# Four heads' value products issued together, one a column quarter, and a transposed division by the softmax sums

**Trace summary.** One profiled execution on the slowest core, in us unless ns is written; L12 is line 12 of the kernel. 1 busy time (PEld: TensorE's weight loads), 2 busy tenths in 40 slices (PEclk: granted clock), 3 DMA queues, 4 the chain that ended last, 5 costly groups with the idle time before them and its releaser, 6 DMA issues.

```text
span 663.2 us, 13070 instructions
## 1 busy us (share of the span) xinstructions
PE 557.4 (84%) x4066; PEld 340.6 (51%) x4066; DVE 469.2 (71%) x1298; ACT 371.4 (56%) x991; POOL 268.3 (40%) x256
## 2 busy tenths in 40 slices
PE   1344765689999999999999999999999999886874
PEld 0113442455467545764676457645774476434434
DVE  3798685588479857985699569956995688459233
ACT  1236941693679357935794578457854785442422
POOL 1367263733743374236523653255334631001010
PEclk9965897799999999999999999999999999999997
DMA  8332300000000000000000000000000000000000
GB/s 315 141 134 86 113 1 8 1 10 10 2 9 3 17 0 5 3 16 0 0 8 8 8 0 8 8 8 0 8 8 2 1 10 10 1 2 2 9 1 9
DMA packets 6667, 16.38 MB, mean 25 GB/s; under 512 B 865, under 2 KB 4193, under 8 KB 5857
## 3 DMA queue, kind: packets, MB, share of 16 engines
q1 hardware_dynamic: 5184, 11.73, 5.0%
q10 hardware_dynamic: 1440, 4.08, 1.7%
HBM read 14.77 MB, written 1.05 MB: 24 GB/s over the span
## 4 chain that ended last, share of the span: by engine, by line
PE 54%; DVE 14%; POOL 13%; issue 12%; ACT 5%; DMA 1%; POOLq 0%; SPq 0%; DVEq 0%; ACTq 0%
PE PS L584 8%; PE PS L450 7%; PE PS L404 7%; PE PS L438 4%; PE PS L617 4%; POOL rot_b L1052 4%; DVE xnm L760 3%; POOL qs L316 3%; PE PS L532 3%; POOL rot L1054 3%; PE PS L569 3%; PE PS L461 3%; POOL ffw L1077 2%; PE PS L430 2%; PE PS L625 2%
## 5 line engine op out<-in xcount | busy, mean ns | idle before, releaser
L992 ACT ACTIVATE ffw<-PS 128x512 f32<-128x512 f32 x128 | 73.4, 596 | 93.4 <-PE PS L584 50.9
L778 DVE RECIPROCAL ffw<-PS 128x256 f32<-128x256 f32 x32 | 56.2, 1758 | 97.7 <-PE PS L591 97.6
L1067 POOL TENSOR_TENSOR ex<-ex,rinv 128x512 f32<-128x512 f32 x64 | 66.2, 1039 | 130.8 <-DVE rinv L708 130.8
L584 PE MATMUL PS<-ffw,vaug 128*32 128x256 f32 x512 | 105.7, 385 | 0.9 <-ACT ffw L992 0.9
L404 PE MATMUL PS<-wqkv,xnT 128*128 128x512 f16 x288 | 77.5, 416 | 33.7 <-DVE wqkv L835 24.7
L960 ACT ACTIVATE ex<-sm,nmax 128x128 f32<-128x128 f32 x256 | 99.8, 399 | 0.3 <-DVE nmax L702 0.2
L760 DVE TENSOR_REDUCE xnm<-PS 128x2 f32<-128x512 f32 x128 | 82.7, 682 | 5.6 <-PE PS L532 5.4
L1052 POOL TENSOR_TENSOR rot_b<-rot_b,rowb 128x512 f32<-128x512 f32 x40 | 55.5, 1387 | 54.1 <-DVE rot_b L684 53.8
L404 PEld LDWEIGHTS PS<-wqkv,xnT 128*128 128x128 f16 x288 | 28.0, 104 | 71.3 <-issue 35.0
L702 DVE CUSTOM_DVE_ANT_0 sm<-PS,k 128x128 f32<-128x128 f32 x256 | 57.9, 285 | 7.1 <-PE PS L430 5.8
L1077 POOL TENSOR_TENSOR ffw<-ffw 128x256 f32<-128x256 f32 x32 | 23.3, 728 | 94.8 <-DVE ffw L778 94.8
(11 more groups left out here) (125 smaller groups left out, 994.6 us busy)
## 6 DMA issues: line engine op xcount, KB each, us to landing
ffw<-in_w_qkv SPq DMA_DIRECT2D x6, 512.0 KB, 12.7
ffw<-in_w_o SPq DMA_DIRECT2D x2, 1024.0 KB, 6.1
rowb<-in_rows ACTq DMA_DIRECT2D x1, 1088.0 KB, 9.6
...
```

What stands on the lines that cost most here:

```text
L584: last = mm(Bk[hg % 2][32 * j:32 * j + 32, 0:T], vaug[:, m, h, :], xpT[:, h % 2, m, :], start=(m == 0), stop=(m == TB - 1))
L992: a.activation(ffw[:, 0, 512 * (h % 2):512 * (h % 2) + 512], Bk[2 + h % 2], ACT.Exp, scale=-1.0).then_inc(sg["xexp"], 1)
L1067: g_.tensor_tensor(ex[:, g % 2], ex[:, g % 2], r, ALU.mult).then_inc(sg["normed"], 1)
```

**Timings so far.**

- Time, median of 3 (lowest to highest): 670.07 us (665.29 to 670.4)
- Span of the profiled execution: 663.2 us
- TensorE (PE) busy: 557.4 us, 84%
- TensorE weight loads (PEld): 340.6 us, 51%
- VectorE (DVE) busy: 469.2 us, 71%
- ScalarE (ACT) busy: 371.4 us, 56%
- GpSimd (POOL) busy: 268.3 us, 40%
- TensorE, 0 to 80 us: 33.84 of 80 us, granted clock 0.81
- TensorE, 80 to 130 us: 29.52 of 50 us, granted clock 0.88
- TensorE, 440 to 520 us: 78.20 of 80 us, granted clock 1.00
- TensorE, 600 to 630 us: 22.80 of 30 us, granted clock 0.94
- TensorE, 630 to 663 us: 21.03 of 33 us, granted clock 0.84

**Reference program.**

```python
def xattn(x, c, attn_mask, wq, bq, wk, bk, wv, bv, wo, bo):   # x, c: (8, 128, 256)
    q = einsum('oi,bit->bot', wq, x) + bq[None, :, None]      # k, v from c in the same way
    ...                                                       # split to (b, 16, 256, 8); rope on q, k
    scores = einsum('bhqc,bhkc->bhqk', q, k) / sqrt(8)
    scores = where(attn_mask == 0, -10000.0, scores)
    p_attn = softmax(scores, axis=-1)
    out = einsum('bhqk,bhkc->bhqc', p_attn, v)
    out = out.transpose(0, 1, 3, 2).reshape(b, 128, 256)
    return einsum('oi,bit->bot', wo, out) + bo[None, :, None]
```

**Modification.** A value step now waits for the exponentials of four heads and issues their 16 records together, going through the four quarters for one half of the keys and then for the other. The exponentials get four buffers in place of two, used again for each group of four. The result of four heads is copied, transposed by TensorE so that positions lie on partitions, and VectorE takes reciprocals of 128 x 8 sums and multiplies the 128 x 64 values by them. The normalised values of all heads, 128 channels side by side, are transposed back, copied, and the output product is one matmul of full depth; its weights are no longer padded. The matmul with `selsum`, the large reciprocals and GpSimd's multiplication are gone. The lists of steps are laid anew for every round, and the second round and the one behind the loop, which used the loop's list before, have lists of their own. A few waits on loads are added where the new first list needs them.

```diff
...
-S.qkv1 C.exp0 C.exp1 S.qkv2 S.rope1 S.keep_x C.transposed0 C.transposed1 S.rope2 S.qkv3 C.pv0 C.exp2 C.transposed2
...
+K.ln_stats S.keep_x S.qkv1 C.exp S.qkv2 S.bias1 S.bias2 S.low1 S.rope1 C.transposed C.exp1 C.exp2 C.transposed1
...
-        xpT = ffw[:, 0, 0:1024].rearrange("p (n m t) -> p n m t", n=2, m=TB)
-        oraw = ffw[:, 0, 1024:2048].rearrange("p (g t) -> p g t", g=XG)
-        bcs = ffw[:, 2, 0:512].rearrange("p (n t) -> p n t", n=2)
+        xpT = ffw[:, 0, :].rearrange("p (n m t) -> p n m t", n=XJ, m=TB)
+        oraw = ffw[:, 2, 0:512].rearrange("p (n t) -> p n t", n=2)
+        onat = ffw[:, 2, 1792:2048].rearrange("p (m c) -> p m c", m=TB)
+        oc = oraw[:, 0, :]
+        oinv = sb("oinv", [P, 2, TB, XJ])
...
         def rounds(eng, steps):
 
-            run(steps, steps_of("SKQ"), S=1, K=0, Q=2)
+            run(steps, SECOND, S=1, K=0, Q=2)
...
-            run(steps, steps_of("SKCF"), S=B - 1, K=B - 2, C=B - 3, F=B - 3)
+            run(steps, NEXT, S=B - 1, K=B - 2, C=B - 3, F=B - 3)
...
-            def c_pv(b, h):
-
-                hg, j = h // XJ, h % XJ
-                wait(pe, "xexp", b, h + 1)
-                if j == 0 and hg >= 2:
-                    wait(pe, "bc", b, hg - 1)
+            def c_pv(b, hg):
+
+                wait(pe, "xexp", b, XJ * (hg + 1))
+                if hg >= 2:
+                    wait(pe, "onorm", b, hg - 1)
                 for m in range(TB):
-                    last = mm(Bk[hg % 2][32 * j:32 * j + 32, 0:T], vaug[:, m, h, :], xpT[:, h % 2, m, :],
-                              start=(m == 0), stop=(m == TB - 1))
+                    for j in range(XJ):
+                        last = mm(Bk[hg % 2][32 * j:32 * j + 32, 0:T], vaug[:, m, hg * XJ + j, :], xpT[:, j, m, :],
+                                  start=(m == 0), stop=(m == TB - 1))
                 last.then_inc(sg["xpv"], 1)
 
-            def c_sums(b, hg):
+            def c_turn(b, hg):
 
                 wait(pe, "oraw", b, hg + 1)
-                mm(Bk[hg % 2][:, T:2 * T], c("selsum"), oraw[:, hg, :], start=True, stop=True).then_inc(sg["bc_ps"], 1)
+                for m in range(TB):
+                    last = nc.tensor.transpose(Bk[hg % 2][:, T + m * P:T + (m + 1) * P], oraw[:, hg % 2, m * P:(m + 1) * P], ident)
+                last.then_inc(sg["turn_ps"], 1)
+
+            def c_back(b, _):
+
+                wait(pe, "onorm", b, XG)
+                for m in range(TB):
+                    last = nc.tensor.transpose(Bk[0][:, m * P:(m + 1) * P], onat[:, m, :], ident)
+                last.then_inc(sg["back_ps"], 1)
 
             def c_wo(b, _):
-                wait(pe, "onorm", b, XG)
-                for hg in range(XG):
-                    last = mm(Bk[0][:, 0:T], xwo_sb[:, hg, :], oraw[:, hg, :], start=(hg == 0), stop=(hg == XG - 1))
-                last.then_inc(sg["wo_ps"], 1)
+                wait(pe, "oc", b, 1)
+                mm(Bk[1][:, 0:T], xwo_sb[:], oc, start=True, stop=True).then_inc(sg["wo_ps"], 1)
 
 
...
-            def c_recip(b, hg):
-                wait(dve, "bc_ps", b, hg + 1)
-                if hg >= 2:
-                    wait(dve, "onorm", b, hg - 1)
-                v.reciprocal(bcs[:, hg % 2, :], Bk[hg % 2][:, T:2 * T]).then_inc(sg["bc"], 1)
+            def c_norm(b, hg):
+                wait(dve, "turn_ps", b, hg + 1)
+                turned_o = Bk[hg % 2][:, T:2 * T].rearrange("p (m j r) -> p m j r", m=TB, r=32)
+                v.reciprocal(oinv[:, hg % 2], turned_o[:, :, :, XC]).then_inc(sg["inv"], 1)
+                wait(dve, "inv", b, hg + 1)
+                v.tensor_tensor(onat[:, :, hg * 32:hg * 32 + 32].rearrange("p m (j c) -> p m j c", c=XC), turned_o[:, :, :, 0:XC],
+                                oinv[:, hg % 2].rearrange("p m (j o) -> p m j o", o=1).to_broadcast([P, TB, XJ, XC]),
+                                ALU.mult).then_inc(sg["onorm"], 1)
 
             def c_x2_out(b, _):
                 wait(dve, "wo_ps", b, 1)
                 wait(dve, "x1r", b, 1)
-                v.tensor_tensor(x2[:], Bk[0][:, 0:T], x1r[:], ALU.add).then_inc(sg["x2"], 1)
+                v.tensor_tensor(x2[:], Bk[1][:, 0:T], x1r[:], ALU.add).then_inc(sg["x2"], 1)
 
 
...
             def c_exp(b, h):
                 wait(act, "st_ps", b, h + 1)
-                if h >= 2:
-                    wait(act, "xpv", b, h - 1)
-                a.activation(ffw[:, 0, 512 * (h % 2):512 * (h % 2) + 512], Bk[2 + h % 2], ACT.Exp, scale=-1.0).then_inc(sg["xexp"], 1)
+                wait(act, "xpv", b, h // XJ)
+                a.activation(xpT[:, h % XJ].rearrange("p m t -> p (m t)"), Bk[2 + h % 2], ACT.Exp, scale=-1.0).then_inc(sg["xexp"], 1)
 
             def c_out(b, hg):
-                wait(act, "xpv", b, XJ * (hg + 1))
-                a.copy(oraw[:, hg, :], Bk[hg % 2][:, 0:T]).then_inc(sg["oraw"], 1)
+                wait(act, "xpv", b, hg + 1)
+                if hg >= 2:
+                    wait(act, "turn_ps", b, hg - 1)
+                a.copy(oraw[:, hg % 2, :], Bk[hg % 2][:, 0:T]).then_inc(sg["oraw"], 1)
+
+            def c_o_out(b, _):
+                wait(act, "back_ps", b, 1)
+                a.copy(oc, Bk[0][:, 0:T]).then_inc(sg["oc"], 1)
 
 
...
-            def c_scale(b, hg):
-                wait(pool, "bc", b, hg + 1)
-                g_.tensor_tensor(oraw[:, hg, :], oraw[:, hg, :], bcs[:, hg % 2, :], ALU.mult).then_inc(sg["onorm"], 1)
-
```

More of the change, by code:

```diff
@@ L39 @@
 for _n, _w in (("ident", P), ("causal", P), ("cos", HD), ("sin", HD), ("xk_cos", T), ("xk_sin", T),
-               ("xq_cos", T), ("xq_sin", T), ("kcol", 1), ("selsum", P)):
+               ("xq_cos", T), ("xq_sin", T), ("kcol", 1)):
     C32[_n] = (_at, _at + _w)
@@ L63 @@
     ln2=3, rstd2=1, xn2=1, xproj=3, xr_mul=4, xr_sum=2, xr_hi=2, xr_lo=2, xv=1, sel_ps=4, kst=2, qst=2, kz=4,
-    nat_ps=16, xmax=16, mt=1, mt_ps=1, mrow=1, qaug=1, st_ps=16, xexp=16, xpv=16, oraw=4, bc_ps=4, bc=4, onorm=4,
+    nat_ps=16, xmax=16, mt=1, mt_ps=1, mrow=1, qaug=1, st_ps=16, xexp=16, xpv=4, oraw=4, turn_ps=4, inv=4, onorm=4, back_ps=1, oc=1,
     wo_ps=1, x1r=1, x2=1)
@@ new lines @@
+S.rope2 S.qkv3 C.transposed2 C.exp3 C.transposed3 S.transpose C.exp4 S.low2 S.high1 C.transposed4 S.v_out C.pv S.rope3
+S.bias3 C.transposed5 C.exp5 C.out C.exp6 C.norm C.exp7 S.rope4 S.qkv4 C.transposed6 S.high2 C.transposed7 C.turn
+S.transpose1 C.transposed8 C.pv1 C.exp8 C.exp9 Q.ln_stats C.out1 C.transposed9 S.transpose2 C.transposed10 S.qkv5
+S.mask C.transposed11 C.exp10 C.exp11 C.norm1 S.transpose3 C.norm2 Q.ln_apply S.mask1 S.scores S.high3 C.transposed12
+C.exp12 K.ln_apply C.norm3 C.pv2 C.exp13 C.transposed13 C.out2 C.turn1 S.low3 C.exp14 S.mask2 C.transposed14 C.exp15
@@ new lines @@
+S.scores1 C.transposed15 S.exp S.scores2 C.out3 C.turn2 S.transpose4 C.pv3 C.turn3 S.high4 S.bias4 C.back C.x2_out
+S.low4 S.recip C.o_out S.scores3 C.wo S.exp1 S.scores4 S.transpose5 F.ln_stats K.proj_k S.mask3 S.recip1 K.v_out
+K.proj_v S.transpose_p F.ln_apply S.copy_p K.proj_q S.exp2 K.rope_k S.exp3 F.transpose_x S.recip2 K.rope_q
+S.transpose_p1 S.scores5 S.pv K.spread S.copy_p1 K.spread1 S.copy_p2 K.spread2 S.transpose_p2 F.low_x F.up_gate F.tanh
+F.up_gate1 S.mask4 S.exp4 F.tanh1 S.pv1 K.spread3 S.o_out F.high S.scores6 K.zero_k S.recip3 F.up_gate2 K.scores
@@ new lines @@
+S.transpose_p3 S.copy_p3 F.act S.exp5 S.mask5 F.act1 S.scores7 Q.transpose_x F.tanh2 F.high1 K.scores1 F.tanh3
+K.scores2 S.o_out1 F.up_gate3 S.mask6 S.low_o K.max F.low S.pv2 S.recip4 S.pv3 K.max1 S.transpose_p4 Q.qkv S.recip5
+K.scores3 S.exp6 K.max2 Q.low_xn S.wo S.transpose_p5 K.scores4 F.high2 F.down K.keep F.act2 K.scores5 S.mask7 S.pv4
+S.pv5 F.act3 S.copy_p4 F.high3 F.low1 F.low2 S.recip6 S.transpose_p6 S.copy_p5 S.exp7 F.low3 K.max3 S.o_out2 S.copy_p6
+K.scores6 K.scores7 K.scores8 S.low_o1 K.scores9 S.copy_p7 Q.rope F.out S.wo1 S.recip7 K.max4 K.max5 S.transpose_p7
@@ L97 @@
+K.scores10 K.max6 K.scores11 K.max7 K.max8 K.scores12 S.low_o2 K.max9 S.pv6 K.max10 Q.high S.pv7 K.scores13 S.wo2
+K.max11 K.max12 S.low_o3 K.scores14 K.max13 K.scores15 S.o_out3 K.max14 K.max15 S.wo3 K.max_transpose K.max_pack
+S.x1_out Q.low K.add_max Q.bias
 """
@@ L107 @@
 BODY = [parsed(word) for word in ORDER.split()]
-def steps_of(chains):
-    return [step for step in BODY if step[0] in chains]
-FIRST = [parsed(word) for word in """
-S.transpose_x S.ln_stats S.bias0 S.bias1 S.ln_apply S.low_xn S.qkv0 W.high_w0 W.low_w0 W.turn0 S.rope0 S.high0
-W.tables W.high_w1 W.low_w1 W.high_w2 S.low0 S.low1 S.qkv1 S.qkv2 S.keep_x W.low_w2 W.turn1 S.rope1 W.high_w3
-S.transpose0 S.transpose1 S.v_out W.low_w3 W.turn2 W.high_w4 S.rope2 S.bias2 W.low_w4 S.bias3 W.turn3 W.high_w5 S.qkv3
@@ L120 @@
[L120 to L128, removed]
+SECOND = [parsed(word) for word in """
+S.keep_x K.ln_stats S.v_out S.rope1 S.qkv1 S.rope2 K.ln_apply S.qkv2 S.transpose S.bias1 S.qkv3 Q.ln_stats S.low1
@@ new lines @@
```

(89 more changed lines are left out.)

**Predicted.** TensorE was taken to set the pace from about 200 to 520 us; 46 us gained there plus 10 at the ends gave 670 - 56 = 614. Predicted 613 us, 8 times in 10 between 594 and 636.

**After the run.** Faster: a run takes 12.1% less time than it did.

The changed kernel takes 587.99 us (median of 4 runs, 586.73 to 589.14) against 668.87 us before: a ratio of 0.879, 95% interval 0.876 to 0.882. The profiled executions span 586.2 and 663.2 us: the one of the kernel before is the fastest of its four runs, so the spans differ by 77.0 us where the medians differ by 80.9.

A forecast was written before the change was run, and what follows sets the result against it.

The forecast's parts named there:

- the loop and the round behind it: Full stage, about 200 to 520 us: about three quarters of up to 77 us shed by TensorE, 80% gained: 46 us.
- all ends of the program: Ends of the program, where chains of latency count: another 10 us, partly from the 1.76 us reciprocals that vanish there.
- The price of a group of four: Value products: four quarters together take 1.0 to 2.0 us, estimated 1.4; 45 us in place of 105.7, 60 off.
- surcharge of 0.4 us for weight loads: Value products: a group estimated at 1.4 us, where 1.0 would be free, as sixteen weight loads must also pass.
- The other TensorE savings: Sums product becomes small transposes, eight pairs turn back, output product shrinks from eight records to two: together about 17 us off.
- 80% of TensorE's savings: Full stage: 80% gained, as products await four exponentials, the four buffers aren't doubled and other engines close in: 46 us.
- The closing stages: End of the program: no price of their own, only part of the 10 us for the ends.
- The latency of the division: Ends of the program: the 1.76 us reciprocals vanish from the latency chains, part of the 10 us there.
- The opening stages: Start of the program: no price of their own, only part of the 10 us for the ends.
- new lists only as a danger: Whole kernel: near 678 us if quarters share one stream, groups starve TensorE and the new orders fit the chip badly.
- The division as mere slack: VectorE loses 56.2 us of reciprocals, gets some 10 us of small operations; GpSimd loses its scaling: mostly creates slack.

**Why the prediction missed its range.**

The forecast was 613 us, with a range of 594 to 636; the kernel took 588.0 us, 80.9 us less than before. The forecast's sum was 46 us for the loop and the round behind it plus 10 us for all ends of the program. In the profiled executions, 77.0 us apart, these two gave 47.9 and 29.1 us. **So the term that failed is the one for the ends,** and the other came out right partly by luck, as said below.

**The main cause of the measured gain is that the value products of four heads stream through four column quarters at once.** A group of sixteen records takes 1.00 us in place of 3.3 us. With all four heads put into one quarter, one head after the other, and everything else as changed, a group took 3.58 us and the kernel 667.0 us, the time of before within 0.6%. That one property is worth 79 us under these lists and with this division.

- *The price of a group of four, forecast as 1.4 us between bounds of 1.0 and 2.0.* The evidence was right: two heads issued back to back had taken 0.99 us where one took 0.98. The surcharge of 0.4 us for weight loads was wrong. Value products fell by 70.6 us, not 60. The trace had the answer, as a second quarter had cost 0.01 us. The Trainium skill, "TensorE: Matmul & The Clock Gate", Part 3, on packing small matmuls, has tiles in different column groups run at the same time at about 4 ns apiece, and 2.38 times the speed for three tiles. The trace agrees in kind, with starts 7 ns apart and 3.6 times the speed for four (3.58 to 1.00 us).

- *The other TensorE savings, forecast as 17 us.* They came to 17.4: the 22.0 + 17.0 us of the sums product and the output product became 12.7 for the transposes of the result, 3.4 for those back and 5.5 for the new output product.

- *The loop and the round behind it, forecast as 46 us.* It was 47.9, but by two errors that cancel. The new code in the lists of before, with one copy moved ahead of other ScalarE work, took 616.2 us and gave 34.0 us in these rounds (62.0 us a loop round, 61.9 for the one behind it); the lists gave the other 13.9. The forecast counted 80% of TensorE's savings as gained, more than the code gave in that order, and nothing for the lists. That the sum fits is luck.

- *The closing stages, forecast inside a lump of 10 us for all ends.* They alone gave 20.4 us, and this is the step that was mis-sized most. With all four heads of a group in one quarter these two stages took 94.4 us against 75.2, that is 19.2 us for eight groups of 2.58 us more. So 93% of what a group costs shows there (to some 3 us, the spread of these stages), though TensorE is busy only 42.2 of the last 66 us of the changed kernel. That it shows because the last two batches have less other work beside them is a reading and wasn't tested. The latency of the division, which the forecast named as a part of the 10 us, acts in the last stage too: with the old division it took 45.2 us in place of 34.8. The lists have little to do with it: the new code in the lists of before took 79.3 us there, 16.3 of the 20.4 us.

- *The opening stages, which had no price of their own.* The changed steps don't run there, but the lists were laid anew, and that took 8.7 us off. Put into the old kernel alone, those lists made the two stages 10.2 us shorter, and the kernel took 657.7 us (0.984, 0.978 to 0.990). The forecast named new lists only as a danger.

- *The division as mere slack.* The forecast said that what VectorE and GpSimd lose mostly creates slack. Grouped products with the old division took 636.2 us, 48 us more than the changed kernel, although TensorE was busy only 26 us more (498.9 against 473.2). In each loop round TensorE waited 2.9 us before the output product, for the chain of reciprocal and multiplication, and its granted clock was 0.50 behind that. In the changed kernel the same spot is this:

```profile
...
290.93 0.44 PE L622 MATMUL PS<-k,ffw 128*128 128x128 f32 x2 [0.49 <-ACT ffw L1047]
292.31 0.44 PE L629 MATMUL PS<-k,ffw 128*128 128x128 f32 x2 [0.94 <-DVE ffw L824]
292.58 0.61 PE L460 MATMUL PS<-kT,qT 128*128 128x128 f16 x8
293.21 0.70 PE L634 MATMUL PS<-ffw,xwo_sb 128*128 128x256 f32 x2
...
```

The transposes back (L629) waited 0.94 us and the output product (L634) shows no wait: the chain is longer in steps but shorter in time, and self attention fits between them. The kernel before had the same old division and waited only 1.03 us there, in its own lists, so the 48 us are a price under the new lists and not of the division by itself.

The parts don't add: quarters 79 us, division 48 us, lists 28 us (49 with the copy left where the lists of before had it), each taken away alone from the changed kernel, make 155 us where the whole is 81. The runs suggest that each part needs the others: fast groups are worth less when TensorE then waits for a reciprocal or for a copy in the wrong place, and with groups of 3.58 us the new lists and the new division together made a loop round 1.4 us longer than in the kernel before. What the grouping gives with neither the new division nor new lists wasn't run, and neither was the old division in lists laid for it and the grouping.
